# A graph network's edge sums: nine segments of edges instead of eight, and sums that may begin six half steps behind a segment

**Profiler page.** One profiled execution on the slowest core, in us unless ns is written; L12 is line 12 of the kernel. 1 busy time (PEld: TensorE's weight loads), 2 busy tenths in 40 slices (PEclk: granted clock), 3 DMA queues, 4 the chain that ended last, 5 costly groups with the idle time before them and its releaser, 6 DMA issues. The chain is left out here.

```text
span 1928.4 us, 28003 instructions
## 1 busy us (share of the span) xinstructions
PE 1335.9 (69%) x9007; PEld 1060.5 (55%) x9098; DVE 1331.3 (69%) x2370; ACT 907.8 (47%) x2148; POOL 889.9 (46%) x844
## 2 busy tenths in 40 slices
PE   4466655667878677877678788777875574088885
PEld 4233434336766456756466666665655453087884
DVE  8665635446677557766676776777655379999994
ACT  1244443356666666655665655665540120144440
POOL 3055565566667676666666565666562100000000
PEclk7577777798889778888798888989978765599997
DMA  4222221246675366763666556665745550265541
GB/s 159 78 67 69 77 77 58 61 123 165 186 187 177 111 183 171 228 173 121 182 210 192 161 157 197 190 178 165 215 120 128 145 147 1 101 225 178 189 147 34
DMA packets 246340, 276.36 MB, mean 143 GB/s; under 512 B 34978, under 2 KB 194113, under 8 KB 242854
## 3 DMA queue, kind: packets, MB, share of 16 engines
q1 hardware_dynamic: 196944, 183.66, 31.7%
q10 hardware_dynamic: 23382, 37.35, 8.5%
q0 software_dynamic: 25856, 53.42, 8.2%
HBM read 163.13 MB, written 111.20 MB: 142 GB/s over the span
## 5 line engine op out<-in xcount | busy, mean ns | idle before, releaser
L1759 POOL DMA_INDIRECT edge_rows<-x_rows,pos x808 | 863.7, 1069 | 581.0 <-DVE x_rows L1449 338.6
L1449 DVE TENSOR_TENSOR x_rows<-ps_wh,h_edge 128x512 f32<-128x512 f32 x202 | 139.1, 688 | 355.9 <-remote 145.1
L1337 ACT ACTIVATE h_edge<-ps_wh,w_col 128x128 f32<-128x128 f32 x808 | 229.8, 367 | 287.1 <-remote 174.3
L1177 PEld LDWEIGHTS ps_d<-back_one,back 128*128 128x128 f32 x2070 | 294.5, 220 | 97.4 <-issue 69.3
L1177 PE MATMUL ps_d<-back_one,back 128*128 128x128 f32 x2070 | 303.6, 305 | 38.0 <-DVE back_one L1477 25.0
L971 PE MATMUL ps_wh<-yard 128*128 128x150 bf16 x1575 | 157.8, 254 | 179.7 <-DVE yard L961 62.0
L1126 PE MATMUL ps_v<-f_t,wf 128*128 128x512 f32 x404 | 256.1, 720 | 15.4 <-DMA f_t<-in_f_t 12.8
L1140 PE MATMUL ps_wh<-wf,filt 128*128 128x128 f32 x1616 | 256.8, 305 | 14.3 <-issue 13.9
L971 PEld LDWEIGHTS ps_wh<-yard 128*128 128x128 bf16 x1575 | 126.3, 109 | 231.6 <-issue 155.8
L1140 PEld LDWEIGHTS ps_wh<-wf,filt 128*128 128x128 f32 x1616 | 224.3, 213 | 17.9 <-issue 16.1
L1477 DVE TENSOR_TENSOR back_one<-back_lo,iota_f 128x384 f32<-128x384 f32 (+6 forms) x309 | 186.6, 604 | 6.9
(11 more groups left out here) (311 smaller groups left out, 1560.0 us busy)
## 6 DMA issues: line engine op xcount, KB each, us to landing
c_tab<-yard SPq DMA_DIRECT2D x25, 1575.0 KB
c_in<-c_tab SPq DMA_DIRECT2D x25, 1575.0 KB, 6.6
dst_bc<-dst ACTq DMA_DIRECT2D x99, 252.0 KB
back<-edge_rows SPq DMA_DIRECT2D x42, 516.0 KB
edge_rows<-x_rows,pos POOLq DMA_INDIRECT x808
back<-edge_rows SPq DMA_DIRECT2D x50, 258.0 KB
back<-edge_rows SPq DMA_DIRECT2D x55, 193.5 KB
m_tab<-yard SPq DMA_DIRECT2D x25, 393.8 KB
```

Source lines behind the costliest of these rows:

```text
L1177: mm = nc.tensor.matmul(acc(m, c), back[:, n % BR, k0 + t, 0:D], back_one[:, m % 2, o + t, :], start=t == 0, stop=t == k1 - k0 - 1, skip_g ...
L1337: copy = nc.scalar.activation(h_edge[:, j, q, :], ps_wh[:, bank, 1, q * D:(q + 1) * D], ACT.Copy, scale=w_col[:, t(q)])
L1449: return nc.vector.tensor_tensor(x_rows[:, r, :, 0:D], ps_wh[:, j, 0, :].rearrange("p (q d) -> p q d", d=D), h_edge[:, j, :, :], ALU.mult)
L1759: return pool.indirect_dma_start(table[s], bass.IndirectOffsetOnAxis(places_here, 0), rows, None)
```

**Starting point.**

| what | value |
|---|---|
| time, median of 3 runs | 1916.96 us (1915.53 to 1929.33) |
| the profiled execution | 1930.64 us |
| its span | 1928.4 us |
| PE busy | 1335.9 us (69%) |
| DVE busy | 1331.3 us (69%) |
| ACT busy | 907.8 us (47%) |
| POOL busy | 889.9 us (46%) |
| `back_one` compares on DVE, L1477 | 309, 186.6 us |
| sums on PE, L1177 | 303.6 us |

**Computes.**

```python
h = x @ W_in + b_in
Wij = ssp(f_ij @ Wf1 + bf1) @ Wf2 + bf2
Wij = Wij * rcut_ij[:, None]
x_ij = h[idx_j] * Wij                       # idx_j = dst, sorted
agg = jax.ops.segment_sum(x_ij, idx_i, num_segments=n_atoms)   # idx_i = src, in no order
out = ssp(agg @ Wo1 + bo1) @ Wo2 + bo2
```

**Change tried.** The seventh segment ends one group earlier, and the eight groups left form two segments of four groups, whose ranges are read back with two tiles each. `LAG` goes from 8 to 6. A set has at most four pieces (there are 512 columns in an accumulator bank). `away`, a table of zeros and ones that marks unused slots, is held in bf16. ScalarE's queue still loads the odd ranges of the last segment.

```diff
-GS = (0, 21, 42, 60, 70, 80, 87, 94, NG)
+GS = (0, 21, 42, 60, 70, 80, 87, 93, 97, NG)
 NS = len(GS) - 1
-KS = (8, 8, 7, 4, 4, 3, 3, 3)
+KS = (8, 8, 7, 4, 4, 3, 3, 2, 2)
...
-LAG = 8
+LAG = 6
...
-        away = held("away", [P, NS, NB, KM])
+        away = held("away", [P, NS, NB, KM], BF16)
...
-                while room_left and n < len(WINDOWS):
+                while room_left and n < len(WINDOWS) and len(pieces) < 4:
...
             def by_act(n):
-                return WINDOWS[n][0] == NS - 1 and n % 2 == 0
+                return WINDOWS[n][0] == NS - 1 and WINDOWS[n][1] % 2 == 1
```

**Estimate beforehand.** In the tail neither TensorE nor VectorE was full; VectorE waited for loads into the ring of eight buffers. Pipeline +11, tail -10 and preparation +1 summed to +2 us, called nothing: 1918 us, range 1905 to 1931 us.

**Effect.** Run time went up by 0.67%.

The changed kernel takes 1937.32 us (median of 26 runs), the kernel before 1924.98 us (26 runs). The ratio is 1.0067, 95% interval 1.0049 to 1.0085: slower by about 12.9 us, small but clear of the noise. The profiled execution took 1947.8 us, with a span of 1945.7 us.

A forecast was written before the change was run, and what follows sets the result against it.

The forecast's parts named there:

- Within 1%: Whole kernel: 92% chance of a time within 1% of before, 4% each for faster or slower by over 1%.
- 58 us of tail against 45 to 52 us for 42 ranges: Tail: now 58 us from the last product; 42 ranges at 8.5 to 10 us for eight take 45 to 52 us.
- the tail loses 6 to 13 us: Tail behind the pipeline: shorter by 6 to 13 us, taken as 10 us in the sum.
- The ring of eight with its waits for loads: Tail: TensorE waits for VectorE, which waited 2.89 us for a load into eight buffers; eight ranges take 8.5 to 10 us.
- The strongest opposite case: Tail: a range costs 1.5 us in the ring whatever its size, so 42 take 63 us; time 1933 us.
- The hidden landing of the last scatter: Tail: the final scatter's landing is hidden behind 17 ranges of the last but one segment, part of the tail's gain.
- +11 us for 35 more tiles summed before its end: Edge pipeline: about 35 more tiles summed by its end, at 0.31 us each, add 11 us.
- One more segment in the preparation, +1 us: Preparation: one more segment adds a microsecond or less, taken as +1 us in the sum.
- The earlier sums only move work: Pipeline: earlier sums of the other segments only move work, with no term in the sum.

**Why the prediction was wrong.**

It forecast 1918 us within 1905 to 1931 us, a sum of +2 us; measured were 1937.32 us and 12.3 us between the medians. "Within 1%" held, the range did not: the forecast called the effect nothing, and it is some 12 us.

**The main cause.** The change makes the tail behind the pipeline longer, although it leaves it fewer tiles (88 instead of 96). They come in 42 ranges and 11 sets instead of 30 ranges and 10 sets, and a range has a price of its own: it holds one of eight load buffers until its set has been multiplied, and for the last but one segment a single queue issues its load, one each 1.15 us. The table parts each tail into its start, in which the last two sets of the pipeline are finished, and the sets left over (single executions). `LAG` is the number of half steps by which sums stay behind the end of a segment, 8 before and 6 in the change; "split" means that each of the eight load buffers was made into two halves for the last two segments.

| kernel | start, us | sets left over, us | ranges, tiles | us a range |
|---|---|---|---|---|
| eight segments, before | 14.0 | 44.5 | 30, 96 | 1.48 |
| eight, `LAG` 6 behind the first five segments alone | 8.3 | 43.3 | 30, 96 | 1.44 |
| eight, `LAG` 6 | 14.8 | 34.5 | 25, 78 | 1.38 |
| nine segments, the change | 13.2 | 52.9 | 42, 88 | 1.26 |
| nine, `LAG` 8 behind the first five segments, else 6 | 15.5 | 60.7 | 44, 92 | 1.38 |
| nine, `LAG` 8 | 6.8 | 64.2 | 50, 104 | 1.28 |
| nine, three tiles a range | 11.9 | 62.9 | 43, 134 | 1.46 |
| nine, split load buffers | 9.7 | 33.8 | 42, 88 | 0.80 |
| eight, split load buffers | 8.3 | 28.2 | 30, 96 | 0.94 |

All four kernels with nine segments and whole buffers are slower than before (ratios 1.0067 to 1.0123), whatever their `LAG` and their tiles for a range; the two others with eight segments and whole buffers are at 0.9995 and 1.0033. That the tail is where the time goes is seen in three kernels with `LAG` 6, timed on one chip. Their last products start at nearly the same time (1441.7 us with eight segments, 1438.4 with nine and split buffers, 1443.4 with nine and three tiles). Their tails took 49.2, 43.5 and 74.8 us, and their times stand in the same order: 1899.87, 1892.25 and 1918.35 us.

How much of the loss goes through the ring is less certain. With the load buffers split into sixteen halves and nothing else changed, the tail of the nine segments fell from 66.1 to 43.5 us and the ratio to before from 1.0067 (1.0049 to 1.0085) to 0.9982 (0.9950 to 1.0015). That is some 16 us, more than the whole loss. But the same split brought the kernel with eight segments to 0.9937 (0.9907 to 0.9967), so 0.45% of the 0.67% between nine and eight is still there.

**The step that failed: 58 us of tail against 45 to 52 us for 42 ranges, "the tail loses 6 to 13 us".** The two numbers do not cover the same work. The 58 us count from the last product, and their first 14.0 us go to sets of the pipeline; the 30 ranges left over took the other 44.5 us. The prediction had taken the 44 us from 1472 to 1516 us for the last segment's 78 tiles, but the 192 matmul records there are 96 tiles, all that the pipeline leaves. Set against 44.5 us, its own 45 to 52 us make the tail longer by 1 to 8 us. Measured were 52.9 us, with the same kind of start (13.2 us) ahead of them: 66.1 us.

The ring of eight with its waits for loads had been read rightly, and its price was a little low: 8.5 to 10 us for eight ranges, where the trace gives 10.3 us at the end of the tail, 10.5 us in its middle and 10.1 us on the mean. Before it was 11.9 us on the mean. So a range did become cheaper, but there are 40% more of them. (The prediction's count of the ranges of before, 31, was one too high.)

The strongest opposite case said 1.5 us for each range whatever its size, and 63 us of tail. It came near the 66.1 us partly by luck: a range cost 1.26 us, and the start, which it had left out too, made up for that.

**The hidden landing of the last scatter** brought nothing that can be seen: the start took 14.0 us before and 13.2 us after. While the last but one segment is summed in the tail, the SP queue alone loads its ranges through the same ring. In the changed kernel's start VectorE once stands still for 4.4 us.

**In the pipeline, +11 us for 35 more tiles summed before its end: not borne out.** The price of 3.1 us for ten tiles came from two neighbouring stretches of one trace, and the one that was taken to be without sums holds a set of six tiles and three adds into `agg_t`. Half steps are irregular, 2.9 to 12.8 us each from product 180 on, so such a difference is mostly chance. From product 192 to 201 the kernel before took 58.9 us and the changed one 58.5 us, with three more sets. From product 180 to 201 the two traces do differ by 5.3 us (144.3 us with 19 sets, 149.5 us with 22), but the seven other kernels, with 18 to 22 sets there, took 140.2 to 143.5 us, and the number of sets does not order them. No price for a set can be read from that. Two wrong terms of opposite sign, this and the tail, had made the sum look balanced.

**One more segment in the preparation, +1 us: held.** The first product starts at 91.98 us instead of 91.49 us.

**"The earlier sums only move work": held in the times, open in the traces.** Eight segments with LAG 6 at the first five ran at 0.9995 (0.9968 to 1.0021). Yet product 180 started later in every kernel with the early LAG 6: at 1320.5 and 1317.0 us against 1313.4 and 1309.0 us with 8 on chips where before takes 1925 to 1927 us, and at 1298.7, 1298.2 and 1301.0 us against 1291.4 and 1283.3 us where it takes 1898 to 1900 us. With `LAG` 6 throughout, the later arrival and the shorter tail (49.2 us) about cancel, and the time is at or just above that of before (1.0033, 1.0000 to 1.0065). What makes the arrival later is open; no run settles it.

**What is also open:** how much of the 0.45% by which eight segments still lead with split buffers is real (0.9937 against 0.9982, with intervals that overlap a little), and what makes it up. The last but one segment, which only the nine-segment kernel sums mostly in its tail, explains a part: with split buffers its sets waited for the loads that one queue issued, 4.5 us a set on the mean, where a set without waits took 2.7 us. VectorE's own work explains little: a set of eight tiles took 2.7 us (11.0 us for four) and one of ten 2.9 us (17.3 us for the six from the add at 1441.32 us to that at 1458.64 us), which is about 1 us over the whole tail of 11 and 10 sets. The two kernels differ in `LAG` as well. No run gave the loads of the last but one segment to both queues.

**What to carry to other kernels.**

When the time of a stretch is set against its replacement, let both begin at the same event: here 14 us of start stood on one side only, and they turned the sign of the term for the tail. Where a ring of buffers is emptied faster than a load comes back, count turns of the ring, not bytes: a turn costs issue, landing and the work until the buffer is free. Cutting each load to two thirds took eight ranges from 11.9 to 10.1 us, while 40% more ranges were needed. Make the buffers as small as the loads and have more of them; here that cost no memory and gave back more than the change had lost, with eight segments as with nine. Then look at the issue: one queue alone issued a load each 1.15 us. The Trainium skill, "DMA: Bandwidth & Descriptors", section "Rules for kernel authors", says to issue a DMA early and wait on its semaphore late, so that its fixed cost overlaps; the trace agrees: with up to twice as many loads ahead VectorE's waits for them fell from 21.5 to 4.4 us. And a price taken from two short stretches of a pipeline with irregular half steps needs a second pair of stretches before it carries a sum.

**What the runs showed of the hardware.**

The SP queue of the nine-segment kernel with split buffers issued 19 loads of a range, nearly all of 129 KB, in 21.15 us, one each 1.15 us, while it waited only 0.6 us for buffers in the whole tail. The trace holds the landing of three loads of this kernel, 2.2, 2.4 and 3.5 us after their issue; this view covers the last two:

```profile
DMA to landing us min/median/max: 2.4/3.0/3.5
```

The Trainium skill, "DMA: Bandwidth & Descriptors", section "Anatomy of one DMA — SWDGE (gpsimd) path", gives a fixed part of about 2.0 us for a DMA of that path; these loads were issued from SP and ScalarE's queues, and no run here parts their fixed cost from the rest.

TensorE's granted clock was 1.00, the level of 2.4 GHz, over the four sets that VectorE fed without a wait (TensorE busy 8.21 of 10.96 us). It was 0.83 and 0.67 on the mean, so partly the level of 1.2 GHz, in the stretches of the changed kernel's tail in which TensorE kept running dry (busy 11.12 of 20.54 us and 14.09 of 21.00 us). 64 matmul records took 8.2 us at the full clock and 11.1 us at the mixed one. What of this reaches the length of the tail, beside the waits themselves, no run parts.
